# Guest pieces in eight recurrent steps: more in the full ones, fewer at the ends

### Which function is being tuned?

```python
def recurrent_block(x, state, ...):                      # layers 0 and 2
    xa = _ln(x, ln1_w, ln1_b)
    sx = previous_row(xa) - xa
    xxx = jnp.tanh((xa + sx * maa_x) @ maa_w1).reshape(b, l, 5, DM)
    xm = xa[:, :, None] + sx[:, :, None] * (maa_stack + jnp.einsum('blfd,fde->blfe', xxx, maa_w2))
    xk, xw, xv, xr, xg = (xm[:, :, j] for j in range(5))
    w = jnp.exp(-jnp.exp(time_decay + jnp.tanh(xw @ td_w1) @ td_w2))
    r, k, v, g = xr @ Wr.T, xk @ Wk.T, xv @ Wv.T, silu(xg @ Wg.T)
    def step(s, rkvw):                                   # scan over the 256 tokens, 32 heads of 16
        a = k_t[..., :, None] * v_t[..., None, :]
        out = jnp.einsum('bhi,bhij->bhj', r_t, u * a + s)
        return a + w_t[..., :, None] * s, out
    x1 = x + group_norm(out) * g @ Wo.T
    xk2, xr2 = token-shifted mixes of _ln(x1)
    return x1 + sigmoid(xr2 @ Wfr.T) * (square(relu(xk2 @ Wfk.T)) @ Wfv.T)

def reference(x, ctx_2048, mask, ...):                   # x, ctx_2048: (8, 256, 512), float32
    x = recurrent_block(x, ctx_2048, ...)                # layer 0
    x = latent_attention(ctx_2048, x, mask, ...)         # kv = concat([ctx, x]) @ kv_w + kv_b
    x = recurrent_block(x, ctx_2048, ...)                # layer 2
    return cross_attention(x, ctx_2048, ...)             # k = ctx @ w_k.T, v = ctx @ w_v.T
```

### Which lines change?

The tables of slots are changed: a full step has eight streamed pieces (two units) in place of four (one unit). In layer 0, step 7 has four pieces in place of eight, and step 8 four in place of eight. In layer 1, steps 0, 1 and 7 have four in place of six, and step 8 two in place of four. Each layer still makes sixteen units. The orders of the last step, the homes of the contexts and the counts that the loop adds to its waits follow from that.

```diff
--- before.py
+++ after.py
@@ -74,10 +74,10 @@
             [E_FR], []]
 DVE_LAST = [[], [G_PG], [D_XT], [V_ROOT, C_OT], [], [], [C_GNT], [], [C_WO], [V_LN2], [D_FV], [], [E_XT], [], [], []]
 POOL_LAST = [[], [], [], [], [], [], [], [], [V_LN2], [], [], [], [], [], [], []]
-PE_END = ([C_OT, D_FV, C_GNT, GUEST, C_WO, GUEST, GUEST, E_XT, GUEST, GUEST, E_FK, E_FR, E_FV, GUEST, GUEST, GUEST],
-          [C_OT, D_FV, C_GNT, GUEST, C_WO, GUEST, E_XT, GUEST, GUEST, E_FK, E_FR, E_FV])
-ACT_END = ([C_OT, C_GNT, GUEST, GUEST, V_NORM2, GUEST, E_XT, GUEST, GUEST, E_FK, E_FR, GUEST, GUEST, GUEST],
-           [C_OT, C_GNT, GUEST, GUEST, V_NORM2, E_XT, GUEST, GUEST, E_FK, E_FR])
+PE_END = ([C_OT, D_FV, C_GNT, GUEST, C_WO, GUEST, E_XT, GUEST, GUEST, E_FK, E_FR, E_FV],
+          [C_OT, D_FV, C_GNT, C_WO, GUEST, E_XT, GUEST, E_FK, E_FR, E_FV])
+ACT_END = ([C_OT, C_GNT, GUEST, GUEST, V_NORM2, E_XT, GUEST, GUEST, E_FK, E_FR],
+           [C_OT, C_GNT, GUEST, V_NORM2, E_XT, GUEST, E_FK, E_FR])
 DVE_END = [V_ROOT, C_OT, D_FV, C_GNT, C_WO, V_LN2, E_XT, E_FV]
 POOL_END = [V_LN2]
 R_ON_POOL = (2, 4, 8, 9, 13, 14)
@@ -86,12 +86,12 @@
 STORE_AT = 12
 FIRST_DECAY_AT = 13
 
-GUEST_SLOTS = ({1: (2, 4, 6, 8, 12, 14), 2: (2, 8, 10, 14), 6: (2, 8, 10, 14), 7: (1, 3, 5, 7, 9, 11, 13, 14), B: range(8)},
-               {0: (2, 4, 6, 8, 10, 14), 1: (2, 4, 6, 8, 10, 14), 2: (2, 8, 10, 14), 6: (2, 8, 10, 14),
-                7: (1, 3, 5, 8, 11, 14), B: range(4)})
+GUEST_SLOTS = ({1: (2, 4, 6, 8, 12, 14), 2: (2, 4, 6, 8, 10, 11, 13, 14), 6: (2, 8, 10, 14), 7: (1, 5, 8, 11), B: range(4)},
+               {0: (2, 5, 8, 14), 1: (2, 5, 8, 14), 2: (2, 4, 6, 8, 10, 11, 13, 14), 6: (2, 8, 10, 14), 7: (1, 5, 8, 11),
+                B: range(2)})
 PRODUCT_SLOTS = ({-1: (13, 14), 0: (2, 3, 5, 8, 10, 11)}, {})
 STREAMED = range(2, 7)
-CONTEXT_IN = ({4: "xin0", 5: "xin1", 7: "xin0"}, {0: "e0", 1: "e1", 2: "e0", 6: "xin0", 7: "xin1"})
+CONTEXT_IN = ({6: "xin0", 7: "xin1"}, {0: "e0", 1: "e1", 7: "xin1"})
 
 RING = 8
 LEAD = 3
@@ -428,13 +428,13 @@
 
                     if p.product >= 0:
                         return store_product(p)
-                    batch, q, sem = st.at(p.batch, 1), p.q, s[f"guest_out{p.out % 2}"]
-                    wait_apart(sp, s, s["guest_made"], st.at(p.made + 1, 8))
+                    batch, q, sem = st.at(p.batch, 2), p.q, s[f"guest_out{p.out % 2}"]
+                    wait_apart(sp, s, s["guest_made"], st.at(p.made + 1, 16))
                     if p.next_weights:
                         load_piece(*p.next_weights)
                     if p.next_batch >= 0:
-                        load_context(p.home, st.at(p.next_batch, 1))
-                    wait_apart(sp, s, s["guest_read"], st.at(p.made + 1, 8))
+                        load_context(p.home, st.at(p.next_batch, 2))
+                    wait_apart(sp, s, s["guest_read"], st.at(p.made + 1, 16))
                     stage = guest_stage(p)
                     if not p.streamed and p.kind == 0:
                         sp.dma_start(guest["keys"][batch][:, 2 * q:2 * q + 2, :], stage.rearrange("p (o t) -> p o t", t=T))\
@@ -489,7 +489,8 @@
                         wait_apart(sp, s, s["tanh_d"], up_to(n, 4, 4))
                         load_guest_weights(wk, wv)
                         for home in ("xin0", "xin1"):
-                            load_context(home, [p.batch for p in pieces_here if p.home == home][0])
+                            for batch in sorted({p.batch for p in pieces_here if p.home == home}):
+                                load_context(home, batch)
                     if st.first_t == 0:
                         for p in pieces_here:
                             if p.t < 0:
@@ -670,13 +671,13 @@
                     if p.product >= 0:
                         return product(p)
                     q, x = p.q, context[p.home]
-                    wait(pe, s["guest_read"], st.at(p.made, 8))
+                    wait(pe, s["guest_read"], st.at(p.made, 16))
                     if p.streamed:
-                        pe.wait_ge(s["guest_gw"], st.at(16 * (p.gw + 1), 16 * 8))
+                        pe.wait_ge(s["guest_gw"], st.at(16 * (p.gw + 1), 16 * 16))
                     elif q == 0:
                         pe.wait_ge(s["guest_w"], 16 * 2 * p.weights)
                     if q == 0:
-                        pe.wait_ge(s[context_sem(p.home)], st.at(16 * p.load, 16))
+                        pe.wait_ge(s[context_sem(p.home)], st.at(16 * p.load, 16 * 2))
                     if not p.streamed and p.kind == 0:
                         for o in range(2):
                             m = keys_tile(guest_bank[:, o * T:(o + 1) * T], guest_weights(p), x, 2 * q + o)
@@ -835,14 +836,14 @@
 
                 def read_piece(st, p):
 
-                    act.wait_ge(s["guest_made"], st.at(p.made + 1, 8))
+                    act.wait_ge(s["guest_made"], st.at(p.made + 1, 16))
                     if p.product >= 0:
                         act.activation(product_out[p.product // 2][:, p.product % 2, :], guest_bank[:, :], ACT.Copy)\
                            .then_inc(s["guest_read"], 1)
                         return
                     stage = guest_stage(p)
                     if p.streamed:
-                        wait(act, s[f"guest_out{(p.out + 1) % 2}"], st.at(16 * ((p.out + 1) // 2), 16 * 4))
+                        wait(act, s[f"guest_out{(p.out + 1) % 2}"], st.at(16 * ((p.out + 1) // 2), 16 * 8))
                     else:
                         wait(act, s[f"guest_out{p.out % 2}"], 16 * (p.out // 2))
                     if p.kind == 0 and guest["bias"]:
```

### What did one profiled run look like?

How to read it: one execution, slowest core, us unless ns; L and a number is a source line. 1 busy time by engine, 2 the same in 40 slices (tenths; PEclk the granted TensorE clock), 3 DMA queues, 4 the chain that set the end, 5 groups by cost and what they waited for, 6 DMA issues and landing times. The chain is left out here.

```text
span 3127.6 us, 38427 instructions
## 1 busy us (share of the span) xinstructions
PE 2760.6 (88%) x13736; PEld 1772.9 (57%) x13736; DVE 1687.0 (54%) x2496; ACT 937.9 (30%) x1807; POOL 1117.2 (36%) x879
## 2 busy tenths in 40 slices
PE   5889998999797799999999999857889989997977
PEld 3555566556454466666656756535556655664544
DVE  1576787777651333434434334115777777786622
ACT  1223223322222334424425335112222332232212
POOL 1566665666530000000000000015675656565400
PEclk9999999999899899999999999978999999998989
DMA  4455454444522400000000000044444444454224
GB/s 164 143 153 148 107 130 117 119 113 117 149 74 78 160 23 16 14 30 16 14 29 5 25 23 1 7 167 105 131 140 111 126 119 115 106 129 140 78 88 155
DMA packets 136763, 288.23 MB, mean 92 GB/s; under 512 B 10992, under 2 KB 54000, under 8 KB 135552
## 3 DMA queue, kind: packets, MB, share of 16 engines
q1 hardware_dynamic: 136576, 285.74, 31.7%
HBM read 241.70 MB, written 44.02 MB: 91 GB/s over the span
## 5 line engine op out<-in xcount | busy, mean ns | idle before, releaser
L1117 DVE TENSOR_TENSOR_SCAN r_ring<-V,r_ring 128x512 f32<-128x512 f32 x512 | 594.5, 1206 | 160.4 <-ACT V L865 149.5
L939 POOL TENSOR_TENSOR r_ring<-r_ring,r_kT 128x1020 f32<-128x1020 f32 x256 | 602.3, 2353 | 0.0
L953 POOL TENSOR_TENSOR r_ring<-r_ring,r_rT 128x1024 f32<-128x1024 f32 x96 | 226.0, 2354 | 225.2 <-DVE r_ring L1117 225.2
L928 POOL TENSOR_TENSOR r_m<-r_m,r_ext 128x1024 f32<-128x1024 f32 x80 | 174.0, 2175 | 304.4 <-DVE r_m L1097 304.4
L1584 POOL TENSOR_TENSOR l_xnew<-l_xtok,l_b 128x512 f32<-128x512 f32 x16 | 19.9, 1264 | 704.2 <-DMA x_after<-l_xnew 662.3
L1302 PE MATMUL D<-l_xnT,l_w 128*128 128x256 f32 x1024 | 240.8, 389 | 17.9 <-DVE l_hidden L1640 11.6
L1380 PE MATMUL D<-l_w,l_hidden 128*128 128x512 f32 x512 | 232.4, 598 | 1.6 <-DVE l_hidden L1640 0.8
L1302 PEld LDWEIGHTS D<-l_xnT,l_w 128*128 128x128 f32 x1024 | 191.3, 192 | 72.4 <-issue 25.3
L1511 ACT ACTIVATE l_probs<-l_probs,l_small 128x512 f32<-128x512 f32 x256 | 182.4, 713 | 118.1 <-DVE l_small L1617 115.7
L1122 DVE TENSOR_TENSOR r_ring<-r_ring,O 128x1024 f32<-128x1024 f32 x160 | 195.3, 1221 | 13.4 <-ACT O L875 8.0
L710 PE MATMUL O<-r_ring,red 128*32 128x256 f32 x2048 | 164.0, 394 | 34.2 <-POOL r_ring L953 22.9
(11 more groups left out here) (208 smaller groups left out, 4765.2 us busy)
## 6 DMA issues: line engine op xcount, KB each, us to landing
r_ring<-v_rows SPq DMA_DIRECT2D x256, 512.0 KB
x_after<-r_xr SPq DMA_DIRECT2D x16, 512.0 KB, 6.8
l_w<-in_l_w SPq DMA_DIRECT2D x2, 4096.0 KB, 24.7
v_rows<-r_vb SPq DMA_DIRECT2D x256, 31.9 KB
r_xin<-in_x SPq DMA_DIRECT2D x8, 512.0 KB, 7.5
r_gc<-in_ctxT SPq DMA_DIRECT2D x8, 512.0 KB, 10.6
r_xr<-in_x SPq DMA_DIRECT2D x8, 512.0 KB, 7.9
l_xtok<-x_after SPq DMA_DIRECT2D x8, 512.0 KB, 3.6
```

The costliest lines, as they stand in the source:

```text
L928: pool.tensor_tensor(m, m, ext[:, :, 1:T + 1], ALU.add).then_inc(s["mixed"], 1)
L939: pool.tensor_tensor(kv[:, :, 1:T], kv[:, :, 1:T], kT[parity][:, c:c + 1, 0:T - 1].broadcast_to([P, 4, T - 1]), ALU.mult).then_inc(s["kv"], 1)
L953: pool.tensor_tensor(ring[g % RING][:, :, :], ring[g % RING][:, :, :], rT[st.parity][:, g // 4:g // 4 + 1, :].broadcast_to([P, 4, T]), ALU ...
L1117: dve.tensor_tensor_scan(half, wrep[:, :], half, 0.0, ALU.mult, ALU.add)\
```

### What were the times without the change?

| | |
|---|---|
| time, median of 3 runs | 3140.2 us (3134.2 to 3142.11) |
| time of the profiled execution, its span | 3129.4 us, 3127.6 us |
| TensorE (PE) busy | 2760.6 us, 88% |
| VectorE (DVE) busy | 1687.0 us, 54% |
| GpSimd (POOL) busy | 1117.2 us, 36% |
| ScalarE (ACT) busy | 937.9 us, 30% |
| mean granted TensorE clock | 0.956 |

### What was expected?

The prediction took TensorE to set the pace of the full recurrent steps. Its terms, 64 us of pieces + 139 of waits + 20 of low clock - 38 saved, gave +185 us, so 3325 us, range 3255 to 3370.

### Did it help?

The kernel now needs 5.9% more time.

The changed kernel takes 3317.6 us (median; 3313.3 to 3337.9, 4 runs) where the kernel before, on the same chip, takes 3137.2 us: the medians differ by 180 us. The ratio of the two kernels on record is 1.0591, with a 95% interval of 1.0558 to 1.0625. The profiled execution spans 3311.4 us.

A forecast was written before the change was run, and what follows sets the result against it.

The forecast's parts named there:

- TensorE sets the pace of the full steps, so work and waits there count almost whole: Full recurrent steps: TensorE is busy 24.48 and 23.62 us of each 26, so added work there counts almost whole.
- 8 us a step for four more pieces: Four full steps of two layers: four more streamed pieces of 1.99 us each, 64 us in all.
- 139 us of waits for weights: Slots 11 and 14 of each full step: waits of about 8.7 us each for the single weight buffer, 17 a step.
- 2.5 us a step for the low clock: Full steps: TensorE runs at its lower clock for a while after such waits, estimated at 20 us in all.
- The other gaps, with a dense product of 7 us in them, should just cover the load: Remaining gaps between streamed pieces: each holds a product of 7 us, which should just cover the load of weights.
- 38 us saved at the ends: Ends of both layers: eight units of two pieces each removed, 58 us, of which 38 us were counted as saved.
- the strongest other way: Full steps: loads land in time, added pieces fill TensorE's idle time, savings stay, about 3102 us; given very little chance.

### Why was the prediction right, and where its terms were off?

The main cause of the slowdown of 180 us is that TensorE waits for the one tile that holds a streamed piece's weights: 138.9 us of waits in the trace of the changed kernel, none in that of the kernel before. In each of the eight full steps two pieces now stand right behind another one, in slots 11 and 14, and the load of their weights, issued only when the piece before is made, takes about 8 us (8.3 and 7.5 us from issue to the start of the waiting piece in the step shown). With a second tile for the weights and the same slots, the kernel took 3191.2 us in place of 3317.6 us, 1.0196 times the kernel before in place of 1.0591. (That kernel leaves out the bonus of the recurrence to make room; the product concerned takes the same 1.89 us.) The time was forecast as 3325 us and measured as 3317.6 us. Point by point:

- **TensorE sets the pace of the full steps, so work and waits there count almost whole.** Held. The forecast for a full step came to 8 + 17.4 + 2.5 = 27.9 us, and a step grew by 26.4 us (105.2 to 131.6 us): 17.5 us of waits for weights and 10.1 us more busy time, less about 1 us of other idle time.
- **8 us a step for four more pieces.** Held. With the second tile TensorE was busy 8.1 us a step longer than in the kernel before. The step as a whole was 11.4 us longer: in the forecast's sum the pieces bring no waits of their own, and with the weights in time they bring 3.3 us, mostly for VectorE. ScalarE reads the piece of slot 13 ahead of the work that VectorE waits for. In the six steps of the changed kernel's windows TensorE has no wait for that line of VectorE (L1085 there).
- **139 us of waits for weights.** The trace has 138.9 us. The total is closer than its parts: the long waits were 8.2 and 9.0 us in the step shown, where 8.7 us was forecast for each. That spacing alone does this was shown both ways: with two of the eight pieces of a step moved to wider gaps and the same work, the kernel took 3240.1 us; with one piece of each full step of the kernel before moved from slot 14 to right behind slot 10, and no work added, it took 3241.8 us beside 3131.4 us.
- **2.5 us a step for the low clock.** Held, at 2.0 us: for the same products TensorE was busy 2.0 us a step longer in the changed kernel than with the second tile, at a granted clock of 0.93 and 0.92 in place of 0.96; the 10.1 us over the kernel before, less 8 us of pieces, leave about the same. Behind waits of 8 to 9 us a piece took 3.65 and 3.78 us in place of 1.99, some 3.4 us a step at a granted clock of 0.81 to 0.91 in windows of 26 us. Part of it came back elsewhere: a product that took 3.32 us before, after a wait of 2.38 us and a short transpose, took 1.89 us. In the trace of the kernel before, the clock was low for a while behind the idle time of 5.35 us: it was granted at 0.50 from 503.80 to 509.80 us and at 1.00 from 510.30 to 515.50 us, as it was while the piece at 473.64 us ran. Behind the reduction, the next two products took 2.08 and 8.77 us where products of the same shapes took 1.14 and 7.17 (rows below), so TensorE lost 3.0 us behind that one wait. The 2.5 us for a step with two waits were the author's estimate and are not worked out from these numbers.
- **The other gaps, with a dense product of 7 us in them, should just cover the load.** Held. The two products of 7 us nearest to the new pieces took 7.13 and 7.17 us in the kernel before. In the changed kernel, from 444 to 578 us, each of the other gaps holds a product of 7.13 or 7.17 us (rows below; the gap from slot 14 to slot 2 of the next step has one at 568.42 us), and the short waits sum to 3.3 us in the whole kernel, the longest 1.3 us.
- **38 us saved at the ends.** This term was too large: it measured 27 us. In the second recurrent layer four pieces, 14.5 us of work at 3.62 us each, were taken from the start and saved 11.8 us, the time from the first load of `x` to the first full step (289.5 to 277.7 us). Four more were taken from its last two steps and saved about 0.6 us: the stretch from the last full step to the next layer grew by 24.9 us, and the full step that it begins with by 25.5. There the pieces had filled TensorE's waits for other engines. The waits for the gated product grew from 0.2 to 7.2 us in those steps, and two dense products then ran in 8.8 and 8.5 us in place of 7.1. By the same reckoning the eight pieces, 29 us of work, taken from the last two steps of the first recurrent layer gave back 12.3 us.

That the sum came within 5 us of the 180 is in part luck. The growth of the eight full steps was forecast as 223 us and came to 211, and the saving at the ends as 38 us and came to 27: two errors of about 11 us that cancel.

The waits for the gated product and for the token-shifted mix are these, TensorE after the full steps of the second recurrent layer, the kernel before:

```profile
PE D L561 <- DVE r_e L1045: 2.5, 1, 2.5
...
PE D L569 <- DVE r_c L1072: 0.2, 1, 0.2
```

and the changed kernel:

```profile
PE D L570 <- DVE r_c L1073: 7.2, 2, 3.8
...
PE D L562 <- DVE r_e L1046: 4.9, 2, 2.7
```

The dense products in the gaps and the two products behind the idle time of 5.35 us are these, TensorE in the first recurrent layer, the kernel before:

```profile
466.01 7.13 PE L569 MATMUL D<-r_wo,r_c 128*128 128x512 f32 x16
...
477.77 7.17 PE L561 MATMUL D<-r_m,r_wr 128*128 128x256 f32 x32
484.87 1.14 PE L578 MATMUL D<-r_th,r_w 64*128 64x256 f32 x8
...
504.80 2.08 PE L578 MATMUL D<-r_th,r_w 64*128 64x256 f32 x8
506.81 8.77 PE L561 MATMUL D<-r_m,r_wg 128*128 128x256 f32 x32
515.52 0.64 PE L710 MATMUL O<-r_ring,red 128*32 128x256 f32 x8
```

and the changed kernel, with the products between slots 2 and 4, 4 and 6, 6 and 8, 8 and 10, and 11 and 13:

```profile
447.31 7.13 PE L570 MATMUL D<-r_wfr,r_e 128*128 128x512 f32 x16
...
459.21 7.17 PE L562 MATMUL D<-r_e,r_wfk 128*128 128x256 f32 x32
...
470.49 7.17 PE L562 MATMUL D<-r_m,r_wv 128*128 128x256 f32 x32
...
482.93 7.13 PE L570 MATMUL D<-r_wfv,r_e 128*128 128x512 f32 x16
...
520.74 7.17 PE L562 MATMUL D<-r_m,r_wr 128*128 128x256 f32 x32
```

The prediction named as the strongest other way that the loads land in time and the pieces fill idle time. The loads did not land in time where two pieces stood together; in the kernel before at least two slots, with a product of 7.13 or 7.17 us in them, had hidden each load.

### What carries over to other kernels?

Before fillers are put closer together in a full stage, take for each pair the work of the waiting engine that lies between them, and set it against the time from the end of the first to the landing of whatever the second one needs, the delay before the issue included. Here 1.5 + 8.3 us stood against 1.7 us of work, and 2.1 + 7.5 us against 0.6; the differences are the waits of 8.2 and 9.0 us, and they counted whole. How much of the 8 us is owed to the 512 KB loads that the same queue issued just ahead was not tested. The single-buffered input cost TensorE 3.3 us in the whole kernel where the gap held a product of 7 us, as in the step shown, and 135.6 us in the sixteen gaps without one. Behind it the next limits showed: another engine's work queued behind its read of the piece (3.3 us of wait in a step), and the single-buffered output, for whose store ScalarE waited up to 8.2 us. Work taken from a stage that waits for other engines anyway gave back little here: 14.5 us of it gave 0.6 us in the last two steps of the second recurrent layer.

### What did the runs show of the hardware?

The long waits had a second price in TensorE's clock. While the piece behind the wait of 8.2 us ran, the granted clock was 0.50 until 519.5 us and 0.53 over the piece; it was 1.00 from 520.17 us on, and the reduction and the product right behind the piece took their usual 0.64 and 7.17 us. Behind the wait of 9.0 us it was 0.50 over the whole piece, and the reduction behind that took 1.08 us. After waits of 8.2, 9.0, 8.7 and 4.85 us the next piece took 3.65, 3.78, 3.72 and 3.78 us, at granted clocks of 0.53, 0.50, 0.52 and 0.50, about twice its usual 1.99 us at 1.00. After a wait of 2.31 us it took 1.99 us at 1.00, though after one of 2.38 us in the kernel before a product took 3.32 us in place of 1.89, at a granted clock of 0.57; so what a short wait did differed from case to case. In busy time the low clock cost 2.0 us a step in the changed kernel (granted 0.93 and 0.92), against the same kernel with a second tile (0.96). It cost 3.3 us a step in the kernel before with one piece moved (0.92 and 0.91), against that kernel unmoved (0.97), though there is one long wait in a step and not two.

The load of 256 KB in rows of 512 bytes took a median of 8.5 to 8.7 us from issue to landing in the kernel before and 7.4 to 7.9 us over the changed kernel; why it is shorter there is not shown.
